# Three fp32r passes and a new order in the model-axis attention; ScalarE normalises the next inputs in the 128-wide self-attention

### Which function is being tuned?

```python
# second: attention along the model axis; each batch has 512 columns, 8 heads of 64
xs, cs = swapaxes(layernorm(x), 1, 2), swapaxes(context, 1, 2)      # 512 x 128 per batch
q = xs @ W_q;  k, v = split(cs @ W_kv, 2)                          # 512 x 512 each
out = softmax((q * 64 ** -0.5) @ k.T) @ v                          # per head: 512 x 512 probabilities
x = x + swapaxes(out @ W_out + b_out, 1, 2)
# fourth: causal self-attention over the 128 rows, 16 heads of 128
q, k, v = split(layernorm(x) @ Wqkv + bqkv, 3)
x = x + softmax(causal(q @ k.T * 128 ** -0.5)) @ v @ Wout + bout
```

### What was edited?

In ma, weights, normalised input, context and attention output are split into a high part (ACT) and a low part (DVE), and every projection and output matmul becomes three fp32r passes. Transposes alone use the two work banks; projections and output share one bank, at most one projection in a step. PE now runs scores, then projection or output, then both heads' transposes, then, every fourth step, the whole product with the values. In sb, ACT normalises the next group's inputs with two instructions per batch instead of one on DVE; ACT makes high parts of the weights before the other work of a step, and DVE makes the lookup terms before the low parts, and in every fourth step both before the copy of Q.

```diff
 model_axis_attention
-    EXTRAS = {3: [("V", 0), ("V", 1)], 4: [("V", 2), ("V", 3)], 5: [("Q", 0)], 7: [("K", 0)], 8: [("Q", 1)],
-              9: [("K", 1)], 12: [("Q", 2)], 13: [("K", 2)], 14: [("Q", 3)], 15: [("K", 3)]}
+    EXTRAS = {2: ("V", 0), 3: ("V", 1), 4: ("V", 2), 5: ("V", 3), 7: ("Q", 0), 8: ("K", 0), 9: ("Q", 1),
+              10: ("K", 1), 11: ("Q", 2), 12: ("K", 2), 13: ("Q", 3), 14: ("K", 3)}
+    OUT_STEP = 6
+    PARTS = ((0, 0), (0, 1), (1, 0))
...
 DVE, step s
-                    for key in extras(s, last):
-                        if key[0] != "V":
-                            low_part((b, last, key))
                     if s + 1 < STEPS or not last:
                         inverse_sum(b, 2 * s + 2)
+                    if s + LOOK < STEPS or not last:
+                        row_max(b, 2 * s + 4)
+                    if s + 1 < STEPS or not last:
                         inverse_sum(b, 2 * s + 3)
                     if s + LOOK < STEPS or not last:
-                        row_max(b, 2 * s + 4)
                         row_max(b, 2 * s + 5)
-                    probs_out((b, last, ("PT", 2 * s + 1)))
+                    key = extra(s, last)
+                    if key is not None and key[0] != "V":
+                        low_part(b, key)
+                    probs_out(b, 2 * s + 1)
+                    if s % T == 3 and not (first and s == 3):
+                        pair_low(b if s > 3 else b - 1, (s // T - 1) % PAIRS)
+                    if s == XN_STEP and not last:
+                        xn_low(b + 1)
+                    if s == CTX_STEP and not last:
+                        ctx_low(b + 1)
...
 ACT, step s
-                    for key in extras(s, last):
-                        (value_out if key[0] == "V" else high_part)((b, last, key))
                     if s % T == 3 and not (first and s == 3):
                         pair_out(b if s > 3 else b - 1, (s // T - 1) % PAIRS)
-                    probs_out((b, last, ("PT", 2 * s)))
+                    key = extra(s, last)
+                    if key is not None:
+                        (value_out if key[0] == "V" else high_part)(b, key)
                     if s + LOOK < STEPS or not last:
                         exps(b, 2 * s + 4)
+                    probs_out(b, 2 * s)
+                    if s + LOOK < STEPS or not last:
                         exps(b, 2 * s + 5)
+                    if s == XN_STEP and not last:
+                        xn_to_high(b + 1)
+                    if s == CTX_STEP and not last:
+                        ctx_to_high(b + 1)
...
 PE
-                if kind == "Q":
-                    ins = pe.matmul(bank[:, :], wq_s[:, cols], xn[:, 0, :], start=True, stop=True)
...
+                for i, (wp, ip) in enumerate(PARTS):
+                    if kind == "Q":
+                        ins = pe.matmul(bank[:, :], wq_s[wp][:, cols], xn_s[ip][:, :], start=i == 0, stop=i == 2)
...
+            def transpose_probs(b, s):
+                pe.wait_ge(probs_ready, b * U + (2 * s + 2))
+                for e in range(2):
+                    pe.wait_ge(t_copied[e], b * STEPS + (s + 1))
+                for e in range(2):
+                    for m in range(T):
+                        ins = pe.transpose(work[e][:, m * P:(m + 1) * P], probs[:, (2 * s + e) % KEPT, m * P:(m + 1) * P], ident[:, :])
+                    ins.then_inc(t_done, 1)
...
-                ins = pe.matmul(y_bank[:, :], wo[:, m, :], oT[:, m, :], start=m == 0, stop=m == PAIRS - 1)
+                    for i, (wp, op) in enumerate(PARTS):
+                        ins = pe.matmul(ebank[:, :], wo[wp][:, m, :], oT[op][:, m, :],
+                                        start=m == 0 and i == 0, stop=m == PAIRS - 1 and i == 2)
...
+                    if s + LOOK < STEPS or not last:
...
+                        score(b, s + LOOK)
+                    key = extra(s, last)
...
+                        project(b, key)
+                    if s == OUT_STEP and not first:
+                        output(b - 1, b * len(order) + (T + 1))
+                    transpose_probs(b, s)
+                    if s % T == 2 and not (first and s < T):
...
 self_attention_128
+    NORM_STEPS = (9, 10, 11, 13)
...
 DVE, step h
+                    crowded = h % GB == 0
                     if h > 0:
                         row_max(n0 + h, h)
                         o_low_part(n0 + (h - 1), h - 1)
                         invert_sums(n0 + h)
-                    if made_in(("Q", h + 1), last):
-                        q_out(n0 + (h + 1), h + 1)
-                    low_pack(n0 + (h + 2), h + 2)
+                        if not crowded:
+                            if made_in(("Q", h + 1), last):
+                                q_out(n0 + (h + 1), h + 1)
+                        make_terms(g * (HEADS // 2) + h // 2, h % 2)
+                        if h == HEADS - 2 and not last:
+                            low_xnT(g + 1, range(KD // 2))
+                        low_pack(n0 + (h + 2), h + 2)
                     if h % GB in (1, 2) and not (last and h // GB == QUADS - 1):
                         low_quad(g * QUADS + (h // GB + 1), h % GB - 1)
+                    if crowded:
+                        q_out(n0 + (h + 1), h + 1)
                     if h == HEADS - 2 and not last:
-                        low_xnT(g + 1)
+                        low_xnT(g + 1, range(KD // 2, KD))
...
-                    if 9 <= h <= 12 and not last:
...
-                        ins = dve.tensor_scalar(xn[:, j, :], x[:, j, :], tmp[1][:, j, 0:1], tmp[3][:, j:j + 1],
-                                                ALU.subtract, ALU.mult)
...
-                    make_terms(g * (HEADS // 2) + h // 2, h % 2)
...
 ACT, step h
                         normalise(n0 + h)
+                        high_pack(n0 + (h + 2), h + 2)
                         if h % GB == 0:
                             v_out(g * QUADS + h // GB, h // GB)
-                    high_pack(n0 + (h + 2), h + 2)
                     if h % GB in (1, 2) and not (last and h // GB == QUADS - 1):
                         high_quad(g * QUADS + (h // GB + 1), h % GB - 1)
+                    if h in NORM_STEPS and not last:
...
+                        act.activation(xn[:, j, :], x[:, j, :], ACT.Identity, bias=negmean[:, j:j + 1]).then_inc(centred, 1)
                     if made_in(("K", h + 1), last):
                         k_out(n0 + (h + 1), h + 1)
...
                     t_out(n0 + h, h)
+                    if h in NORM_STEPS and not last:
...
+                        ins = act.mul(xn[:, j, :], xn[:, j, :], tmp[3][:, j:j + 1])
```

More of the change, by code:

```diff
@@ L640, in model_axis_attention, with extra, split @@
     SCALE = DH ** -0.5
-    EXTRAS = {3: [("V", 0), ("V", 1)], 4: [("V", 2), ("V", 3)], 5: [("Q", 0)], 7: [("K", 0)], 8: [("Q", 1)],
-              9: [("K", 1)], 12: [("Q", 2)], 13: [("K", 2)], 14: [("Q", 3)], 15: [("K", 3)]}
[L645 to L649, removed]
+    EXTRAS = {2: ("V", 0), 3: ("V", 1), 4: ("V", 2), 5: ("V", 3), 7: ("Q", 0), 8: ("K", 0), 9: ("Q", 1),
+              10: ("K", 1), 11: ("Q", 2), 12: ("K", 2), 13: ("Q", 3), 14: ("K", 3)}
+    OUT_STEP = 6
+    PARTS = ((0, 0), (0, 1), (1, 0))
+    order = list(EXTRAS.values())
     first_uses = [(kind, m) for m in range(PAIRS) for kind in "QK"]
-    FIRST, WORK = len(first_uses), len(uses_of(False))
-    assert FIRST % 2 == 0 and WORK % 2 == 0
-    index = {last: {key: i for i, key in enumerate(uses_of(last))} for last in (False, True)}
+    def extra(s, last):
+        key = EXTRAS.get(s)
+        return None if key is None or (last and key[0] != "V") else key
     with Stage(nc, "ma") as st:
-        wq_s = st.sb("wq", [P, HEADS * DH])
-        wkv_s = st.sb("wkv", [P, 2 * HEADS * DH])
-        wo = st.sb("wo", [P, PAIRS, P])
+        def split(name, shape):
+            return [st.sb(f"{name}_{n}", shape, F32R) for n in ("high", "low")]
+        wq_raw, wq_s = st.sb("wq_raw", [P, HEADS * DH]), split("wq", [P, HEADS * DH])
+        wkv_raw, wkv_s = st.sb("wkv_raw", [P, 2 * HEADS * DH]), split("wkv", [P, 2 * HEADS * DH])
+        wo_raw, wo = st.sb("wo_raw", [P, PAIRS, P]), split("wo", [P, PAIRS, P])
         bo = st.sb("bo", [P, 1])
@@ L667, in model_axis_attention @@
         c_s = st.sb("ctx", [P, D])
-        qT = [st.sb(f"qT_{n}", [P, PAIRS, D], F32R) for n in ("high", "low")]
-        kT = [st.sb(f"kT_{n}", [P, PAIRS, D], F32R) for n in ("high", "low")]
+        xn_s, c_split = split("xn_split", [P, D]), split("ctx_split", [P, D])
+        qT, kT = split("qT", [P, PAIRS, D]), split("kT", [P, PAIRS, D])
         v = st.sb("v", [P, T, HEADS, DH])
@@ L680, in model_axis_attention @@
         obank = st.bank("obank")
-        y_bank = st.bank("y_bank")
-        w_in, x_in_s, ctx_in, xres_in, stored = (st.sem(s) for s in ("w_in", "x_in", "ctx_in", "xres_in", "stored"))
-        consts, made = st.sem("consts"), st.sem("made")
+        ebank = st.bank("ebank")
```

(196 more changed lines are left out.)

51 lines of the change are left out of this document (33 added, 18 removed).

### What did one profiled run look like?

How to read it: one execution, slowest core, us unless ns; L and a number is a source line. 1 busy time by engine, 2 the same in 40 slices (tenths; PEclk the granted TensorE clock), 3 DMA queues, 4 the chain that set the end, 5 groups by cost and what they waited for, 6 DMA issues and landing times. The chain is left out here.

```text
span 3606.6 us, 53878 instructions
## 1 busy us (share of the span) xinstructions
PE 3158.0 (88%) x17332; PEld 2118.4 (59%) x17332; DVE 2030.2 (56%) x4041; ACT 1737.8 (48%) x4658; POOL 1493.9 (41%) x1101
## 2 busy tenths in 40 slices
PE   8997999999999994465598998999898699969999
PEld 6674444444444442222277777777777577747777
DVE  4433666666666663888556666666656466542221
ACT  4333666666666664445444444444444366641111
POOL 2111555455554552111157667567667444410000
PEclk9998999999999997777699999999999799989999
DMA  2111000000000003111232232322322311031000
GB/s 82 35 58 36 9 21 12 23 12 15 20 12 23 12 9 122 35 35 44 68 108 94 89 110 86 117 94 70 115 83 74 106 49 49 25 142 35 35 23 12
DMA packets 76080, 198.23 MB, mean 55 GB/s; under 512 B 5792, under 2 KB 7328, under 8 KB 72736
## 3 DMA queue, kind: packets, MB, share of 16 engines
q1 hardware_dynamic: 75936, 196.27, 16.4%
HBM read 162.56 MB, written 33.69 MB: 54 GB/s over the span
## 5 line engine op out<-in xcount | busy, mean ns | idle before, releaser
L780 POOL TENSOR_TENSOR ma_probs<-ma_probs,ma_rsum 128x512 f32<-128x512 f32 x512 | 520.3, 1040 | 486.8 <-DVE ma_rsum L800 486.7
L1575 POOL TENSOR_TENSOR sb_terms<-sb_terms 128x1040 f32<-128x1040 f32 (+2 forms) x160 | 518.7, 3242 | 339.4 <-DVE sb_terms L1658 331.9
L794 DVE TENSOR_REDUCE ma_negmax<-ma_scores 128x1 f32<-128x512 f32 x512 | 327.2, 681 | 123.7 <-PE ma_scores L936 122.9
L861 ACT ACTIVATE ma_probs<-ma_scores,ma_negmax 128x512 f32<-128x512 f32 x512 | 347.7, 686 | 20.9 <-DVE ma_negmax L794 16.1
L945 PE MATMUL ma_work<-ma_ident,ma_probs 128*128 128x128 f32 x2048 | 308.2, 283 | 10.3 <-DVE ma_kT_low L808 7.0
L945 PEld LDWEIGHTS ma_work<-ma_ident,ma_probs 128*128 128x128 f32 x2048 | 216.3, 140 | 136.1 <-issue 112.5
L883 ACT COPY ma_probsT<-ma_work 128x512 f32<-128x512 f32 x256 | 149.9, 586 | 212.5 <-PE ma_work L945 212.4
L956 PE MATMUL ma_obank<-ma_probsT,ma_v 128*64 128x512 f32 x1024 | 247.7, 605 | 0.8 <-ACT ma_probsT L883 0.8
L1658 DVE TENSOR_SCALAR sb_terms<-sb_idx,sb_table 128x520 f32<-128x520 int32 x512 | 241.2, 540 | 0.0
L1732 ACT ACTIVATE sb_probs<-sb_ring,sb_negmax 128x128 f32<-128x128 f32 x256 | 90.5, 366 | 283.5 <-DVE sb_negmax L1633 283.5
L1615 DVE TENSOR_TENSOR sb_w_low<-sb_w_raw,sb_w_high 128x1536 fp32r<-128x1536 f32 x66 | 153.3, 2323 | 106.4 <-ACT sb_w_high L1720 106.4
(11 more groups left out here) (319 smaller groups left out, 7563.2 us busy)
## 6 DMA issues: line engine op xcount, KB each, us to landing
sb_w_raw<-in_sb_packs SPq DMA_DIRECT2D x66, 768.0 KB, 4.7
sb_wv_raw<-in_sb_w_quads SPq DMA_DIRECT2D x16, 1024.0 KB, 5.4
sb_idx<-in_tm_indices SPq DMA_DIRECT2D x32, 260.0 KB, 2.7
looked_up<-sb_found SPq DMA_DIRECT2D x32, 260.0 KB, 5.1
tm_row_low<-looked_up SPq DMA_DIRECT2D x5, 1040.0 KB, 12.1
sa_x<-in_x SPq DMA_DIRECT2D x4, 1024.0 KB, 9.2
sa_xres<-in_x SPq DMA_DIRECT2D x4, 1024.0 KB, 8.2
stream<-sa_y SPq DMA_DIRECT2D x4, 1024.0 KB, 5.3
```

The lines of the kernel that those rows point to most:

```text
L780: pool.tensor_tensor(probs[:, r, :], probs[:, r, :], rsum[:, r:r + 1].broadcast_to([P, D]), ALU.mult).then_inc(probs_ready, 1)
L794: dve.tensor_reduce(negmax[:, u % KEPT:u % KEPT + 1], scores[u % RING][:, :], AX.X, ALU.max, negate=True).then_inc(negmax_ready, 1)
L861: act.activation(probs[:, r, :], scores[u % RING][:, :], ACT.Exp, bias=negmax[:, r:r + 1], accum_out=sums[:, r:r + 1]).then_inc(exps_ready, 1)
L1575: pool.tensor_tensor(out, left, right, ALU.add).then_inc(sums_made, 1)
```

### How long did it take before?

| | |
|---|---|
| time, median of 3 runs | 3610.42 us (3604.84 to 3611.75) |
| profiled execution: time, span | 3608.54 us, 3606.6 us |
| busy share of the span | PE 88%, DVE 56%, ACT 48%, POOL 41% |
| L794 DVE row maximum of ma | 512 times, mean 681 ns |
| L815 DVE copy of transposes, ma | 256 times, mean 680 ns |
| L861 ACT exponential, ma | 512 times, mean 686 ns |
| L883 ACT copy of transposes, ma | 256 times, mean 586 ns |
| L1658 DVE lookup term, sb | 512 times, mean 540 ns |
| L1615 DVE low part of weights, sb | 66 times, mean 2323 ns, 106.4 us idle before, released by ACT |

### What happened to the run time?

The edit saved 2.7% of the run time.

The changed kernel takes 3515.18 us (median of 4 runs, 3513.67 to 3519.96) against 3611.09 us (4 runs, 3604.84 to 3622.72) on the same chip: ratio 0.9728, 95% interval 0.9716 to 0.9739. Its profiled execution took 3514.29 us, span 3512.6 us.

What follows compares the result with a forecast made beforehand. The prediction took PE to bound the model-axis stage. About 60 us there and about 35 us in the self-attention stage made 95 us, so 3515 us, between 3475 and 3570.

Steps and rivals of the forecast that it cites:

- the model-axis stage gave 83 us, not 60: Model-axis stage: some 90 us saved in 16 batches, less 1.5 us a batch and 5 us for splitting weights; about 60 remain.
- the self-attention stage 21, not 35: Self-attention stage: 40 us gained by the new order, some 5 given back by ACT's normalisation; about 35 remain.
- PE is the bound there: Model-axis stage: PE busy 98 of 100 us, DVE and ACT 63 each; only what PE is spared counts.
- Three passes save 0.35 us a projection, 5 us a batch with the outputs: Model-axis stage: 0.35 us saved for each of 12 projections a batch, 0.2 us for each of four output matmuls.
- A tighter step costs 1.5 us a batch: Model-axis stage: PE waits for both copies before any transpose, ACT and DVE need about 3 us each; 1.5 us a batch lost.
- my 24: Model-axis stage: the loss of 1.5 us a batch from the tighter step, over 16 batches.
- I had counted 13, for the whole values product: Model-axis stage: 0.8 us a batch saved because four halves of the value product no longer begin anew.
- the order gains 40 us: Self-attention stage: weights and lookup terms made earlier cut PE's 49.5 us of waits for the output's low part; 40 us gained.
- ScalarE's normalisation costs 5: Self-attention stage: ACT's added normalisation sits before the copy of K, for which PE already waits 13.5 us; some 5 lost.
- Other stages stay as they are: Outside the model-axis and self-attention stages: the forecast's sum of 95 us holds no gain or loss.

### Why the time was right and the reasons were not

The forecast, 3515 us, met the measured 3515.18 us. It rests on errors that cancel: the model-axis stage gave 83 us, not 60, the self-attention stage 21, not 35, and 11 us were lost where none were expected.

- **The main cause** of the 96 us is the model-axis stage, 1010.5 to 927.5 us in the traces; with this half alone the kernel took 3540.40 against 3610.36 us. Of its 83 us, 29 come from the passes and 54 from the rest of the rearrangement. That PE is the bound there was right: in a stretch of 100 us it is busy 98 before and after.
- **Three passes save 0.35 us a projection, 5 us a batch with the outputs.** Mis-sized. With the new order and one fp32 matmul in place of the passes the stage took 956.6 us, so the passes give 29 us, 1.8 a batch. I had set three passes of 0.23 us against 1.06 us for the fp32 matmul. But some 0.19 us of the 1.06 come from its neighbours: its first half holds PE for 0.53 us and its second, ahead of the scores, for 0.52, where a row of such matmuls takes 0.43 each. I expected that passes in the number format of the scores would be spared this. They are not: with three passes the last score pass holds PE for 0.32 us and the projection's first pass for 0.34, against 0.23 otherwise; with one fp32 matmul the last score pass holds it for 0.32 too, and the first half again for 0.53. The surcharge stays because it goes with the change from 64 rows of weights to 128, not with the format. So a projection takes 0.80 to 0.88 us on average, against 0.96 to 0.98 as one fp32 matmul in the same order.
- **A tighter step costs 1.5 us a batch.** Failed in its sign. PE does wait ahead of the transposes, 4.2 us for the copies that I had named and 18.0 us for POOL, which I had not, together near my 24. But the new order saves 54 us beside the passes: 61 at the transposes and 9 each at the values product and the projections, less 24 that the scores and 1 that the outputs give back. I had counted 13, for the whole values product. Before, projections shared the transposes' two banks, and the second head's transposes waited for a projection's two copies. The own bank alone, in the old order, gave only 12 us of the stage. From there, the new lists on VectorE and ScalarE alone cost 44 us, PE's new order alone 18, and both together, in a kernel that also splits inputs and weights, save 41: the gain is that each engine takes its work in the order in which PE makes it.
- **In the self-attention stage the order gains 40 us and ScalarE's normalisation costs 5.** Failed on both sides. The wait for the output's low part fell as foreseen, from 59.6 to 9.0 us. But PE's waits in the stage add up to 85.8 us after 88.6 (first layer norm aside): 25.3 are now for weights, made last, and 29.2 for inputs split around them, where 11.3 were. The stage is 21 us shorter all the same, with 27.5 us less at the 1.2 GHz clock; as a pass starts 0.43 us after the other there and 0.233 at 2.4 GHz, that is about 13 us, an estimate; some 5 us are not placed. The moved normalisation, booked as a loss, is the condition of the gain: with the new order but VectorE normalising the kernel took 3539.94 us, no less than with the old stage (3540.40), because its 12 instructions then took 4.39 us each under GpSimd's additions. On ScalarE each becomes two of 0.72 us.
- **Other stages stay as they are.** Failed. The untouched grouped-query stage took 351.1 us after 340.4, and between 343.8 and 355.7 in the traces of the nine experiments; in the four of these with the old model-axis order it took 346.5 to 347.8, so that part of the loss comes without the change of that stage. 10.4 us more lie at 1.2 GHz, about 5 us by the estimate above, and PE idles 5.6 us at the head of two groups with nothing that it waited for. Such gaps of about 5 us are in all five traces with the three passes, 0.6 us in the one with one fp32 matmul in the new order, none in those with the old model-axis order. In each of the ten gaps of the five traces a transfer on the profile's instruction queue starts within 0.6 us of the moment at which PE stops. Instructions that come late would fit this, but it was not tried, and the cause stays open.

### What carries over to other kernels?

When several in-order engines pass work along, reorder all their lists at once: half of this reordering was slower than none, while the whole was worth more than the cheaper matmuls. Price a matmul by the distance between starts, and keep the price of changing the shape of the weights (here 64 rows or columns to 128 and back) apart from the price of the pass. Before giving an engine new neighbours in time, look at what its partner on the same memory is doing then: an instruction's length in one order is not its length in another.

### What did the runs show of the hardware?

- VectorE's normalisation of 128x512 fp32 took 0.54 us alone. In the kernel before six of its twelve began under an addition of GpSimd and took 1.51 to 1.54 us; placed under longer additions they took 4.39 us on average, each to the end of the addition and 0.28 to 0.29 us more. VectorE's lookup terms took 0.48 us alone in either kernel; 30 of 512 in the kernel before and 147 in the changed one ran beside GpSimd, at 1.52 and 1.45 us on average, and their mean rose from 540 to 758 ns, that of GpSimd's additions from 3242 to 3849. The Trainium skill, "SBUF — State Buffer", section "Who interferes with whom", says that a VectorE instruction in a mode that takes both of its ports, as `tensor_scalar` can, and one of GpSimd shut each other out for the whole instruction. The rows agree with the shutting out; the mode of an instruction they do not show.
- In a wait of 7.72 us for the transposed inputs in the changed kernel the granted clock fell to 0.50 (1.2 GHz), and the passes behind it started 0.43 us apart where they otherwise start 0.233 apart.
- Where the weights change between 128 rows by 128 columns and 64 rows or 64 columns, the last matmul ahead of the change holds PE about 0.09 us longer, whatever the number formats: from a score pass to a projection 0.32 us, fp32r or fp32, against 0.23 within passes; from a transpose to the product with the values, both fp32, 0.20 against 0.11; from that product to scores 0.52 against 0.43. From an fp32r pass to an fp32 transpose of the same shape it is 0.23, as within passes.
- A 128x512 fp32 matmul runs as two records 0.43 us apart, an fp32r pass holds PE for 0.233: three passes take 0.70 us and one fp32 matmul 0.86, surcharges aside.
